# Empty expert tiles first, their rows fetched before the scatters have landed, and no filler products

### What is the reference?

```python
def _L0_ffn_ref(x, W_gate, b_gate, W_e, b_e):
    TOP_K = 2
    logits = x @ W_gate + b_gate
    _, top_idx = jax.lax.top_k(logits, TOP_K)
    y_all = jax.nn.relu(jnp.einsum('bsd,edh->bseh', x, W_e) + b_e)
    y = jnp.take_along_axis(y_all, top_idx[..., None], axis=2)
    return y.mean(axis=2)
...
    x = x + _L0_attn_ref(_layernorm(x, axis=-1), ...)
    x = x + _L0_ffn_ref(_layernorm(x, axis=-1), ...)
```

### Which lines change?

The empty slot tiles get the first numbers: the ends of the experts are shifted so that the last one is at 23. Each of the first three tiles has a wait count in `needs_rows`: 1 where it is empty (its zeros were written long ago) and 2 where it holds tokens. The semaphore `rows_there` gets 1 when the zeros are in the table and 2 when all scatters have landed. The buffers of the first three fetches move off the memory that the scatters still read. An empty tile's expert is number 0 now instead of 7. All filler products go.

```diff
...
+EMPTY = 3
...
+        shifted = sb("shifted", [P, EXPERTS])
+        unused = sb("unused", [P, SLOT_TILES])
+        place_of = sb("place_of", [P, SLOT_TILES])
+        needs_rows = sb("needs_rows", [P, EMPTY], I32)
...
-        rows = [over(f"rows{j}", [P, ROW], at_rows + 4 * (HID + 8) * j) for j in range(AHEAD)]
+        rows = [over(f"rows{j}", [P, ROW], place) for j, place in enumerate(
+            [at_cst, at_cst + 4 * (HID + 8), at_blank] + [at_rows + 4 * (HID + 8) * k for k in range(AHEAD - EMPTY)])]
...
+        unused_ready = sem("unused_ready")
+        rows_there = sem("rows_there")
...
@@ -386,14 +396,18 @@
             for e in range(4, LATE):
                 expert(e)
 
-            sp.wait_ge(plan_ready, 2)
+            sp.wait_ge(plan_ready, 3)
             places = [nc.sync.value_load(slot_tile[0:1, n:n + 1], min_val=0, max_val=DUMMY + DUMMIES - 1)
                       for n in range(AHEAD)]
             for e in range(LATE):
                 sp.wait_ge(we_in[e], 32)
                 sp.sem_inc(at_hand, 1)
-            sp.wait_ge(scattered, 16 * TILES * TOP_K)
             for n in range(AHEAD):
+                if n < EMPTY:
+                    there = nc.sync.value_load(needs_rows[0:1, n:n + 1], min_val=1, max_val=2)
+                    sp.wait_ge(rows_there, there)
+                elif n == EMPTY:
+                    sp.wait_ge(rows_there, 2)
                 sp.dma_start(rows[n][:, :], slots_at[places[n]]).then_inc(rows_in[n], 16)
             sp.wait_ge(y_last, TILES)
             for e in range(LATE, EXPERTS):
@@ -517,6 +531,7 @@
 
             pool.wait_ge(ids_made, 1)
             pool.wait_ge(blanked, 16 * (DUMMY + DUMMIES))
+            pool.sem_inc(rows_there, 1)
             for t in range(TILES):
                 pool.wait_ge(xn_ready, TILES + t + 1)
                 pool.wait_ge(slot_ready, 2 * (t // G2 + 1))
@@ -524,6 +539,9 @@
                     nc.gpsimd.indirect_dma_start(
                         slot_rows, bass.IndirectOffsetOnAxis(ap=slots[:, t, k:k + 1], axis=0),
                         yacc[:, t, :], None).then_inc(scattered, 16)
+
+            pool.wait_ge(scattered, 16 * TILES * TOP_K)
+            pool.sem_inc(rows_there, 1)
 
             def give_rows(n):
 
@@ -1038,21 +1056,31 @@
                 upto = rc[:, ENDS:ENDS + EXPERTS * EXPERTS].rearrange("p (a b) -> p a b", a=EXPERTS)
                 link(nc.vector.tensor_tensor(full[:, :, :], upto, count[:, :].unsqueeze(1).broadcast_to(grid), ALU.mult))
                 link(nc.vector.tensor_reduce(ends[:, :], full[:, :, :], AX_X, ALU.add))
+                link(nc.vector.tensor_scalar(shifted[:, :], ends[:, :], ends[:, EXPERTS - 1:], float(SLOT_TILES),
+                                             ALU.subtract, ALU.add))
                 wide = [P, SLOT_TILES, EXPERTS]
                 numbers = rc[:, SLOT:SLOT + SLOT_TILES]
-                link(nc.vector.tensor_tensor(past[:, :, :], ends[:, :].unsqueeze(1).broadcast_to(wide),
+                nc.vector.tensor_scalar(unused[:, :], numbers, ends[:, EXPERTS - 1:], float(SLOT_TILES),
+                                        ALU.add, ALU.is_lt).then_inc(unused_ready, 1)
+                link(nc.vector.tensor_tensor(past[:, :, :], shifted[:, :].unsqueeze(1).broadcast_to(wide),
                                              numbers.unsqueeze(2).broadcast_to(wide), ALU.is_le))
                 link(nc.vector.tensor_reduce(which[:, :], past[:, :, :], AX_X, ALU.add))
-                nc.vector.tensor_scalar(slot_expert[:, :], which[:, :], float(EXPERTS - 1), None,
-                                        ALU.min).then_inc(plan_ready, 1)
+                nc.vector.tensor_copy(slot_expert[:, :], which[:, :]).then_inc(plan_ready, 1)
                 link(nc.vector.tensor_tensor(past[:, :, :], past[:, :, :], count[:, :].unsqueeze(1).broadcast_to(wide), ALU.mult))
                 link(nc.vector.tensor_reduce(start[:, :], past[:, :, :], AX_X, ALU.add))
-                link(nc.vector.scalar_tensor_tensor(which[:, :], which[:, :], float(AREA // P), numbers, ALU.mult, ALU.add))
+                dve.wait_ge(unused_ready, 1)
+                nc.vector.tensor_scalar(needs_rows[:, :], unused[:, 0:EMPTY], -1.0, 2.0, ALU.mult, ALU.add).then_inc(plan_ready, 1)
+                link(nc.vector.tensor_scalar(place_of[:, :], numbers, ends[:, EXPERTS - 1:], -float(SLOT_TILES),
+                                             ALU.add, ALU.add))
+                link(nc.vector.scalar_tensor_tensor(place_of[:, :], unused[:, :], float(DUMMY + DUMMIES), place_of[:, :],
+                                                    ALU.mult, ALU.add))
+                link(nc.vector.scalar_tensor_tensor(which[:, :], which[:, :], float(AREA // P), place_of[:, :],
+                                                    ALU.mult, ALU.add))
                 nc.vector.tensor_tensor(slot_tile[:, :], which[:, :], start[:, :], ALU.subtract).then_inc(plan_ready, 1)
                 nc.vector.tensor_scalar(edge[:, :], slot_expert[:, :], float(AREA), float(AREA),
                                         ALU.mult, ALU.add).then_inc(order_ready, 1)
                 link(nc.vector.tensor_tensor(leads[:, :], rc[:, LEAD:LEAD + LEADS],
-                                             ends[:, EXPERTS - 2:EXPERTS - 1].broadcast_to([P, LEADS]), ALU.is_lt))
+                                             shifted[:, EXPERTS - 2:EXPERTS - 1].broadcast_to([P, LEADS]), ALU.is_lt))
                 link(nc.vector.tensor_scalar(leads[:, :], leads[:, :], 16.0, None, ALU.mult))
                 with nc.allow_low_precision(reason="sums of whole numbers below 2 ** 8"):
                     nc.vector.tensor_reduce(first_lane[:, :], leads[:, :].rearrange("p (a j) -> p j a", j=TURNS), AX_X,
@@ -1164,7 +1192,7 @@
             place(3)
             plan()
 
-            dve.wait_ge(plan_ready, 2)
+            dve.wait_ge(plan_ready, 3)
             dve.wait_ge(be_in, 16)
             gathered_lo(0)
             for n in range(SLOT_TILES):
@@ -1465,12 +1493,6 @@
                     last = nc.tensor.matmul(ps_proj[0][:, 0:EXPERTS], every[:, :], sel[:, u, :],
                                             start=u == 0, stop=u == TILES - 1)
                 last.then_inc(total_done, 1)
-
-            def keep_warm(n):
-
-                pe.wait_ge(x2_ready, 7)
-                for _ in range(n):
-                    nc.tensor.matmul(ps_t[:, :], ident[:, :], blank[:, 0:HID], start=True, stop=True)
 
             def turn_rows(n):
 
@@ -1559,23 +1581,19 @@
             turn_x2(5)
             place(2)
             place(3)
-            keep_warm(1)
             logits(4)
             logits(5)
             turn_x2(6)
             turn_x2(7)
-            keep_warm(1)
             place(4)
             place(5)
             logits(6)
             logits(7)
-            keep_warm(1)
             place(6)
             place(7)
             totals()
-            keep_warm(9)
-
-            pe.wait_ge(plan_ready, 2)
+
+            pe.wait_ge(plan_ready, 3)
             turn_rows(0)
             for n in range(SLOT_TILES):
                 if n + 1 < SLOT_TILES:
```

More of the change, by code:

```diff
@@ L130, in layer @@
         yacc = sb("yacc", [P, TILES, ROW])
+        at_cst = here()
         cst = [sb(f"cst{j}", [P, CCOLS]) for j in range(2)]
@@ L151, in layer @@
         negm = sb("negm", [P, TILES])
+        at_blank = here()
         blank = sb("blank", [P, ROW])
```

### Where does the old version spend its time?

The page is one execution under the profiler, slowest core; times in us unless marked ns, Lnnn a source line. Parts: engine busy times, 40 slices in busy tenths (PEclk is TensorE's granted clock), DMA queues, the critical chain, the costliest instruction groups (busy, mean ns, idle before and its releaser), DMA issues.

```text
span 1283.1 us, 21779 instructions
## 1 busy us (share of the span) xinstructions
PE 1245.9 (97%) x7348; PEld 1082.3 (84%) x7348; DVE 517.5 (40%) x1116; ACT 444.4 (35%) x914; POOL 272.3 (21%) x217
## 2 busy tenths in 40 slices
PE   6999999999999999999999999999999999998993
PEld 5898888889898888888898988888888989875782
DVE  5233333343434333343434343333434343375555
ACT  4433333333333333333333333333333333342331
POOL 4221211212122211122121222111211212214221
PEclk9999999999999999999999999999999999998997
DMA  8322222112222222221122222222112222188847
GB/s 281 95 87 78 87 87 70 57 62 86 86 86 86 78 78 86 86 65 58 65 86 86 86 86 71 84 86 86 62 54 72 86 86 87 47 303 304 308 138 246
DMA packets 53410, 135.67 MB, mean 106 GB/s; under 512 B 5696, under 2 KB 9920, under 8 KB 49024
## 3 DMA queue, kind: packets, MB, share of 16 engines
q1 hardware_dynamic: 50256, 124.97, 29.7%
q0 software_dynamic: 3120, 10.26, 2.2%
HBM read 87.32 MB, written 47.89 MB: 105 GB/s over the span
## 4 chain that ended last, share of the span: by engine, by line
PE 94%; DVE 3%; DMA 1%; issue 1%; ACT 1%; SPq 0%; DVEq 0%; POOLq 0%
PE ps_proj L1189 15%; PE ps_proj L1191 15%; PE ps_proj L1190 15%; PE ps_vo L1191 10%; PE ps_vo L1189 10%; PE ps_vo L1190 9%; PE ps_o L1256 4%; PE ps_s L1215 4%; PE ps_o L1261 4%; PE ps_kv L1251 4%; PE ps_t L1213 2%; PE ps_t L1473 1%; PE ps_o L1483 1%; DVE stats L805 1%; DMA given<-lanes 0%
## 5 line engine op out<-in xcount | busy, mean ns | idle before, releaser
L1189 PE MATMUL ps_proj<-xl,wh 128*128 128x512 f32 x768 | 323.5, 421 | 1.9 <-DVE xl L822 1.9
L1191 PE MATMUL ps_proj<-xh,wl 128*128 128x512 f32 x768 | 302.0, 393 | 0.0
L1190 PE MATMUL ps_proj<-xh,wh 128*128 128x512 f32 x768 | 299.6, 390 | 0.0
L584 ACT ACTIVATE kn<-ps_t,cst 128x128 f32<-128x128 f32 x210 | 77.1, 367 | 431.5 <-PE ps_t L1213 431.5
L863 DVE TENSOR_TENSOR pm<-ps_s,cst 128x128 f32<-128x128 f32 x240 | 70.0, 291 | 338.3 <-PE ps_s L1215 338.3
L470 POOL TENSOR_TENSOR qdT<-qT,cst 128x512 f32<-128x512 f32 x62 | 94.6, 1526 | 384.2 <-ACT qT L616 202.9
L1191 PEld LDWEIGHTS ps_proj<-xh,wl 128*128 128x128 f32 x768 | 144.1, 188 | 33.7
L1189 PEld LDWEIGHTS ps_proj<-xl,wh 128*128 128x128 f32 x768 | 145.2, 189 | 23.9 <-DVE xl L822 2.8
L1190 PEld LDWEIGHTS ps_proj<-xh,wh 128*128 128x128 f32 x768 | 145.4, 189 | 22.6
L1189 PE MATMUL ps_vo<-wl,xh 128*128 128x256 f32 x512 | 154.4, 302 | 0.0
L881 DVE SCALAR_TENSOR_TENSOR kv<-kv,cst,ps_kv 128x128 f32<-128x128 f32 x180 | 62.6, 348 | 214.0 <-PE ps_kv L1251 214.0
(11 more groups left out here) (210 smaller groups left out, 1916.0 us busy)
## 6 DMA issues: line engine op xcount, KB each, us to landing
raw<-weights SPq DMA_DIRECT2D x33, 1280.0 KB, 6.9
slots_at<-blank SPq DMA_DIRECT2D x71, 258.0 KB, 7.3
piece<-experts SPq DMA_DIRECT2D x32, 256.0 KB, 2.8
pieces_hi<-piece_hi SPq DMA_DIRECT2D x32, 256.0 KB, 2.0
pieces_lo<-piece_lo SPq DMA_DIRECT2D x32, 256.0 KB, 2.0
we<-pieces_hi SPq DMA_DIRECT2D x8, 1024.0 KB, 10.5
we<-pieces_lo SPq DMA_DIRECT2D x8, 1024.0 KB, 13.6
rows<-slots_at SPq DMA_DIRECT2D x23, 258.0 KB, 4.0
```

The costliest lines, as they stand in the source:

```text
L584: nc.scalar.activation(kn_sb[:, :], ps_t[:, 0:HD], ACT.Copy, scale=cst[prev][:, KD:KD + 1]).then_inc(kn_ready, 1)
L1189: nc.tensor.matmul(ps, stat[0], mov[1], start=first, stop=False)
L1190: nc.tensor.matmul(ps, stat[0], mov[0], start=False, stop=False)
L1191: return nc.tensor.matmul(ps, stat[1], mov[0], start=False, stop=last)
```

### How fast was the old version?

| | |
|---|---|
| median of 3 runs | 1290.71 us (1288.28 to 1291.58) |
| profiled execution, its own time | 1284.96 us |
| its span | 1283.1 us |
| PE busy | 1245.9 us, 97% of the span |
| PEld busy | 1082.3 us, 84% |
| DVE busy | 517.5 us, 40% |
| ACT busy | 444.4 us, 35% |
| POOL busy | 272.3 us, 21% |
| mean granted clock | 0.989 |

### What was predicted before the run?

The prediction took TensorE to be short of rows, not work, where the change acts. It set 4.5 us gained against 2 to 5 lost, close to nothing, and forecast 1289.5 us, with 1286 to 1293.5 holding it 8 times in 10.

### What happened to the run time?

The edit hardly moved the run time (+0.32%).

The changed kernel is slower: 1292.39 us (median of 22 runs, 1290.31 to 1295.16) against 1288.64 us for the kernel before in 22 runs beside them (1285.10 to 1291.73). The ratio is 1.0032, 95% interval 1.0025 to 1.0040, so about 4 us are lost (3.75 us between the medians).

What follows compares the result with a forecast made beforehand.

Steps and rivals of the forecast that it cites:

- this wait and its delay (some 9.7 us): At the end: the first-lane gather waits for about three tiles more, its adds start late, 0 to 2.5 us lost.
- The earlier first product, 3 to 4 us: Start of expert loop: empty tiles' fetch issued at 1180 to 1181, first product near 1186, 3 to 4 us gained.
- The plan got longer: Before the first fetch: some five small vector operations added to the plan, about 1 us.
- They give back perhaps 1 us: Ahead of the plan: removing the small filler products gains perhaps 1 us.
- The clock term, 2 to 2.5 us: First expert tile or two: without the filler products they meet half clock, some 2 to 2.5 us lost.

### Why was the prediction wrong?

The prediction was 1289.5 us, within 0.3% of before, from 4.5 us gained against 2 to 5 lost. Measured were 1292.39 us against 1288.64, ratio 1.0032 (1.0025 to 1.0040). The measured time lies inside the range that was given, 1286 to 1293.5, but not for the reasons given, and the ratio is just over the 0.3% beyond which the prediction gave "slower" one chance in ten. The losses were foreseen; the gains did not come. On the traces of the two kernels the first expert product came 1.3 us later instead of 3 to 4 earlier, the expert products took 1.2 us longer, and the stretch behind them 3.1 us longer.

**The main cause of the loss** is the gather of the lower lanes at the end. It waits for all tiles but the last expert's. With the empty tiles last, those tiles gave it time to land under the remaining products; with the empty tiles first only the last expert's two tiles come behind it, and they are nearly done when it is issued. That is at 1264.49 instead of 1252.68, 0.4 us ahead of the last product instead of 9.7, and the vector engine waits 8.55 us for it. From the last product to the end it is 20.8 us in the kernel before, 23.8 in the changed one, 23.8 in the kernel before with only this wait added, and 20.8 in the changed one with only the order of tiles put back: 3.0 us, on the trace, in either direction. The times say it less sharply. The wait alone cost 2.0 us in the medians (ratio 1.0014, interval 1.0000 to 1.0028), and the changed kernel with the order put back lost 1.1 us less than the changed kernel by the medians, 2.3 less by the ratios. The prediction saw this wait and its delay (some 9.7 us) rightly and put its price at 0 to 2.5 us; at 3.0 it was somewhat undersized.

**The earlier first product, 3 to 4 us, is the step that failed.** It was taken that the fetch of the first rows would go out at 1180 to 1181, soon after the plan, because the wait for the scatters was what held it. It went out at 1185.09. The sync engine first reads seven places from memory into registers, 0.67 us apart, then the wait count, and by then the scatters had landed 2.6 us before. In the kernel before the same reads ran while the scatters were landing and ended at 1182.8, so that the wait for the scatters stood out by only some 0.7 us (an estimate from the rows of both kernels). The prediction named the reads and gave them a microsecond or two together; in the trace of before their starts alone span 4.0 us (1178.3 to 1182.3). With each place read just ahead of its own fetch, the first product came 3.6 us earlier after the first scatter than in the changed kernel, so the reads were what held it. Of these 3.6 us 2.0 were lost again, since the rows of the eighth tile, fetched behind 4 MB of weights, landed no earlier; that kernel took 1290.75 us (ratio 1.0020, interval 1.0006 to 1.0033). The Trainium skill, "DMA: Bandwidth & Descriptors", section "Latency and other measured facts", gives such a load a floor of about 600 ns. The trace of the changed kernel has 261 to 535 ns for the load alone, below that floor, and the measurement decides; from one read to the next, with the instructions behind the load, it is 0.67 us. Eight loads at the page's figure would come to 4.8 us, an estimate.

**The plan got longer, 1.04 us,** as the prediction said ("about 1 us"), and since the reads follow the plan, it moved the first fetch (0.95 us later) and with it the first product: 1.3 us later. The rest lies between the two: the transposes of the second tile stand ahead of the first product, its fetch goes out 1.1 us after the first one, behind a read of its own wait count, and its four transposes take 1.12 us at half clock, where four took 0.65 before. On the trace that is the second part of the loss. The changed kernel with the order put back keeps the longer plan and the reads and has no fillers, and it took 2.6 us more than before in the medians, 1.8 by the ratio (1.0014, interval 1.0002 to 1.0027). So the two parts, some 2 us for the gather and some 2 for the rest, make up the 4 us within the noise; the second is not split further by any run.

**"They give back perhaps 1 us", said of the small fillers ahead of the plan, did not come true.** The plan started 18.00 us after the first scatter before (1175.20 - 1157.20) and 18.04 us after it in the changed kernel (1175.22 - 1157.18). Without the fillers the last logits started earlier, but at half clock: sixteen products took 3.56 us, where they had taken 1.93. The last scatter did go out earlier, at 1179.88 instead of 1181.08, but the reads outlasted it. Half clock has a price in this place too: in the execution of the kernel before with only the gather's wait added, the granted clock stayed at 1.00 from 1166 to 1174, where it fell to 0.50 in the profiled execution of before, and the plan started 16.60 us after the first scatter.

**The clock term, 2 to 2.5 us, was oversized for the profiled pair, and its premise was not safe.** From the first to the last product it was 1.2 us: 72.96 us before and 74.17 after. But the fillers do not reliably keep full clock. The kernel before with only the gather's wait added ran its fillers and still had its first tile at 0.50, with 75.69 us from first to last product, 2.7 more than the profiled execution of before; and the changed kernel with the fillers put back had half clock in its first tile too and took 1292.97 us, no less than without. So no run shows that the lost fillers made the kernel slower. The clock also differs from run to run of one kernel: of the 32 runs of the kernel before taken beside the experiments, nine had a mean granted clock of 0.986 or 0.987 and a median of 1290.50 us, the other 23 had 0.988 to 0.990 and 1287.46 us. In which stretch the nine ran slower no trace shows. The Trainium skill, "TensorE: Matmul & The Clock Gate", section "What's actually happening", says "the default state is throttled, and activity releases the throttle". The traces agree in the main: in the changed kernel 0.50 while TensorE stood idle (1178 to 1180) and 1.00 from 1194 on, in the second tile; with the fillers put back it was still 1.00 in an idle stretch (1188 to 1190) and fell behind it, in the first tile.

### What carries over to other kernels?

Before a wait is moved out of the way, look at what else ends at the same moment on that engine: register reads count as no busy time in the profile, and here they hid behind the wait and took its place. When work is put in another order, ask what used it as cover at its old place: empty tiles at the end cost products but hid a gather that takes over 9 us. A gain at the start of a pipeline is kept only as far as the transfers further on have slack: of 3.6 us gained by later register reads 2.0 were lost again.

### What did the runs show that was not expected?

A register read by the sync engine costs about 0.7 us in line, and seven of them ended within 1.3 us of the landing of the last scatters in both kernels, some 0.7 us ahead of it before and 1.3 us behind it after. The longest fetch of rows takes 12.8 us from issue to landing in the kernel before and 13.2 in the changed one, and it stalls neither; in the changed kernel with each place read just ahead of its own fetch, and so a start 3.6 us earlier, it takes 13.15 us behind 4 MB of weights, and TensorE waits for it. Half clock in the first expert tile comes with fillers and without; the profiled execution of before, with full clock there, was one of its fastest (1284.96 us, where the median is 1288.64).
